# Head sums of the first layer: matmuls of 32 output columns on quarters of the PSUM partitions

### What is the reference?

```python
x = x + L0_xattn(layernorm(x), ctx)      # the stage of the change
# q = Wq t(x) + bq, k = Wk ctx + bk, v = Wv ctx + bv   (64 channels = 8 heads x 8)
# score[head, w, pos] = sum over the head's 8 channels of q[c, pos] * k[c, pos + w - 8]
# p = softmax over the 16 window positions w;  out = sum_w p * v[c, pos + w - 8];  Wo, bo
x = x + L0_ffn(layernorm(x))             # then three more pairs of attention and ffn
```

### Which lines change?

The summing matrix is now two blocks of 32 columns instead of eight of 128. Tile t writes the 32 PSUM partitions that begin at 32 x (t mod 4); tiles 0 to 3 start a quarter, tiles 4 to 7 add to it in its other 16 columns. So the heads lie in another order on the partitions, and the spreading matrix is rearranged to match. The number of matmuls, their moving operand and the semaphores stay.

```diff
-        E0, o = at("head_sum", [P, T, P], F32, o)
+        E0, o = at("head_sum", [P, 2, 32], F32, o)
...
                     for e in range(2):
-                        last = pe.matmul(ps[("y", "oT")[h]][:, :], E0[:, 2 * m + e, :], qk_prod[2 * m + e],
-                                         start=(m + e == 0), stop=(m + e == T // 2))
+                        t = 2 * m + e
+                        c = 32 * (t % 4)
+                        last = pe.matmul(ps[("y", "oT")[h]][c:c + 32, :], E0[:, t // 4, :], qk_prod[t],
+                                         start=(t < 4), stop=(t >= 4))
                     last.then_inc(sem("sum_mm"), 1)
...
-    head = np.zeros((P, T, P), f32)
+    head = np.zeros((P, 2, 32), f32)
+    spread = np.zeros((P, T, P), f32)
     for t in range(T):
-        head[c, t, t * 16 + c // 8] = 1.0
+        head[c, t // 4, t // 4 * 16 + c // 8] = 1.0
+        spread[t % 4 * 32 + t // 4 * 16 + c // 8, t, c] = 1.0
...
-        "head_spread": np.ascontiguousarray(head.transpose(2, 1, 0)),
+        "head_spread": spread,
```

### What did one profiled run look like?

One profiled execution on the slowest core, in us unless ns is written; L12 is line 12 of the kernel. 1 busy time (PEld: TensorE's weight loads), 2 busy tenths in 40 slices (PEclk: granted clock), 3 DMA queues, 4 the chain that ended last, 5 costly groups with the idle time before them and its releaser, 6 DMA issues.

```text
span 2138.9 us, 31850 instructions
## 1 busy us (share of the span) xinstructions
PE 2055.3 (96%) x11786; PEld 1735.8 (81%) x11786; DVE 1492.4 (70%) x2968; ACT 779.7 (36%) x1586; POOL 568.3 (27%) x435
## 2 busy tenths in 40 slices
PE   7978988999998899999999999899999999999998
PEld 3435667999986788888888888689999999999997
DVE  6778866777785567666666766766676666766685
ACT  2031034443343444444444444333333333333323
POOL 0017962110102223223223322322223222232212
PEclk9998999999996899999999999999999999999999
DMA  3001001100001011011001100101101011010001
GB/s 114 0 0 40 3 28 33 32 27 23 17 3 53 22 42 43 23 36 50 26 32 43 35 26 20 50 16 35 36 23 41 18 35 35 23 37 22 25 11 40
DMA packets 26712, 65.15 MB, mean 30 GB/s; under 512 B 4992, under 2 KB 6144, under 8 KB 26560
## 3 DMA queue, kind: packets, MB, share of 16 engines
q1 hardware_dynamic: 25472, 61.02, 8.8%
q10 hardware_dynamic: 1088, 2.10, 0.3%
HBM read 61.01 MB, written 2.10 MB: 30 GB/s over the span
## 4 chain that ended last, share of the span: by engine, by line
PE 91%; DVE 4%; issue 2%; ACT 1%; POOL 1%; DMA 0%; SPq 0%; DVEq 0%; POOLq 0%; ACTq 0%
PE ps_y L354 7%; PE ps_y L356 7%; PE ps_y L355 7%; PE ps_q L354 7%; PE ps_q L355 7%; PE ps_q L356 7%; PE ps_s L631 6%; PE ps_kv L356 6%; PE ps_kv L355 6%; PE ps_kv L354 6%; PE ps_qT L616 3%; PE ps_y L397 3%; PE ps_oT L397 3%; PE ps_oT L354 2%; PE ps_oT L356 2%
## 5 line engine op out<-in xcount | busy, mean ns | idle before, releaser
L1119 POOL TENSOR_TENSOR rnorm<-meansq,mhalf 128x5 f32<-128x5 f32 (+1 forms) x128 | 159.2, 1244 | 966.7 <-DVE meansq L1527 966.7
L1523 DVE TENSOR_REDUCE sumsq<-squares 128x5 f32<-128x640 f32 (+1 forms) x128 | 113.5, 887 | 290.1 <-ACT squares L917 290.1
L354 PE MATMUL ps_kv<-wqkv_hi,hT_hi 128*128 128x256 f32 (+1 forms) x1024 | 289.5, 283 | 5.7 <-DVE qk_hat L1542 5.7
L356 PE MATMUL ps_kv<-wqkv_hi,hT_lo 128*128 128x256 f32 (+1 forms) x1024 | 289.7, 283 | 0.0
L355 PE MATMUL ps_kv<-wqkv_lo,hT_hi 128*128 128x256 f32 (+1 forms) x1024 | 289.1, 282 | 0.0
L756 ACT ACTIVATE oT_hi<-ps_oT 128x512 fp32r<-128x512 f32 (+2 forms) x256 | 117.8, 460 | 442.7 <-PE ps_oT L356 441.6
L354 PE MATMUL ps_y<-wo_hi,oT_hi 128*128 128x512 f32 x608 | 255.5, 420 | 10.4 <-DVE oT_lo L1238 10.4
L354 PE MATMUL ps_q<-wqkv_hi,hT_hi 128*128 128x512 f32 (+1 forms) x640 | 248.0, 388 | 0.0
L355 PE MATMUL ps_q<-wqkv_lo,hT_hi 128*128 128x512 f32 (+1 forms) x640 | 246.1, 385 | 0.0
L356 PE MATMUL ps_q<-wqkv_hi,hT_lo 128*128 128x512 f32 (+1 forms) x640 | 245.7, 384 | 0.0
L356 PE MATMUL ps_y<-wo_hi,oT_lo 128*128 128x512 f32 x608 | 242.3, 398 | 0.0
(11 more groups left out here) (312 smaller groups left out, 4405.5 us busy)
## 6 DMA issues: line engine op xcount, KB each, us to landing
stage<-in_l_qkv SPq DMA_DIRECT2D x64, 384.0 KB, 3.0
stage<-in_l_o SPq DMA_DIRECT2D x36, 512.0 KB, 3.6
stage<-in_l_qkv SPq DMA_DIRECT2D x16, 288.0 KB, 2.8
x<-in_x ACTq DMA_DIRECT2D x4, 512.0 KB, 8.7
ctxn<-in_ctx SPq DMA_DIRECT2D x4, 512.0 KB, 10.8
ctxT<-in_ctxT SPq DMA_DIRECT2D x1, 2048.0 KB, 7.7
out_x<-x SPq DMA_DIRECT2D x8, 256.0 KB, 2.0
stage<-in_f_ar SPq DMA_DIRECT2D x4, 324.0 KB, 2.7
```

The costliest lines, as they stand in the source:

```text
L354: pe.matmul(out, sh, mh, start=(k == 0), stop=False)
L356: last = pe.matmul(out, sl, mh, start=False, stop=(k == n - 1))
L1119: pool.tensor_tensor(rs[:, 0:k], ms[:, 0:k], mhalf[:, 0:k], ALU.pow).then_inc(sem("rnorm"), 1)
L1523: dve.tensor_reduce(ss[:, 0:nq], sq[:, 0:nq * d].rearrange("p (h c) -> p h c", h=nq), AX.X, ALU.add)\
```

### How fast was the old version?

| | |
|---|---|
| time, median of 3 runs (lowest to highest) | 2143.27 us (2142.06 to 7172.89) |
| the profiled execution's own time | 2140.77 us |
| its span | 2138.9 us |
| TensorE matmuls busy | 2055.3 us, 96% of the span |
| TensorE weight loads busy | 1735.8 us, 81% |
| VectorE busy | 1492.4 us, 70% |
| ScalarE busy | 779.7 us, 36% |
| GpSimd busy | 568.3 us, 27% |
| head sums (L397), two banks of 128 records each | 56.3 + 56.2 us, 593 and 592 ns a record |

### What happened to the run time?

Change in run time: -1.3%.

The changed kernel took 2114.41 us (median of 4 runs, 2107.96 to 2118.2) against 2144.28 us of the kernel before (median of 4 runs). The ratio is 0.9865 with a 95% interval of 0.9848 to 0.9882; it leaves out one run of the kernel before that took 7172.89 us, and the median of the other three is 2143.27 us. So the change is worth about 29 us, 1.35%. The profiled execution took 2114.61 us, its span is 2112.8 us.

What follows compares the result with a forecast made beforehand. TensorE was taken to bound the head sums before, VectorE after: 64 x 1.15 + 15 x 0.60 = 82.6 us from 33.9, sums ending at 118.2 instead of 145.3. 2143.3 - 27 = 2116 us, 8 in 10 between 2111 and 2132.

Steps and rivals of the forecast that it cites:

- TensorE set the pace before: First layer's head sums, 35.2 to 145.2 us: TensorE busy for 109.99 of 110.00 us, 6.87 us a window.
- one narrower matmul gains nothing: Head-sum matmuls: their number and 512 moving columns stay, so a single matmul gains nothing; only running side by side can gain.
- VectorE sets the pace afterwards: Head-sum stage after the change: below about 5.2 us a window, VectorE's products set the pace.
- A window would cost TensorE about 3.4 us: Head-sum window: if only one tile's last record overlaps the next tile's first, about 8 x 0.43 = 3.4 us.
- The stage's sum: Head sums: products take 82.6 us from 33.9, ending at 116.5; last four records end at 118.2 instead of 145.3.
- The later stages move forward as a whole: Stages behind the head sums: they wait for the sums and move forward together, clock left at 0.75 right behind the stage.
- The smaller load lies off the path: Load of the summing matrix: its smaller size is off the path that sets the time; no gain was priced.

### Why was the prediction right, and where it was off?

The main cause is the overlap of matmuls that write different quarters of the PSUM partitions. With the 32-column matmuls all on one quarter the kernel took 2141.79 us against 2141.25 us of the kernel before, and a window of head sums 6.87 us as before; with neighbours on different quarters the kernel took 2114.41 us. In the trace two records of the changed kernel start within about 0.03 us of each other, and four cover 1.05 us instead of the 1.88 that a distance of 0.43 us would give. The Trainium skill states the rule behind it (page TensorEngine Tiling (Array Packing), section Tiling Modes, Key Properties: "Tiles operate independently"); the trace agrees.

Point by point:

- **TensorE set the pace before, and one narrower matmul gains nothing.** Right. A record takes 0.59 us in both kernels, and the kernel with all of them on one quarter gained nothing from its weight loads of about 110 ns instead of 190.
- **VectorE sets the pace afterwards, at about 5.2 us a window.** Right: 5.14 us. When three of the four products of a window were cut to 8 of the 512 positions, the window fell to 2.38 us and the kernel to 2070.75 us, so TensorE did not hold the stage.
- **A window would cost TensorE about 3.4 us if only neighbouring records overlapped.** Too cautious: with the products cut short TensorE passed a window in 2.38 us, 6.87 / 2.38 = 2.9 times as fast as before. It still waited 0.69 us a window for the one full product, so its own pace is that or better, and how much better isn't shown. The time doesn't hang on it, since both values lie below VectorE's pace. For three column tiles of 32 columns the Trainium skill gives a measured speedup of 2.38 times (page TensorE: Matmul & The Clock Gate, Part 3: Packing small matmuls); here four quarters with float32 operands came to 2.9 times at least.
- **The stage's sum, 84.3 us from the first product to the last record (33.9 to 118.2).** Measured 114.08 - 31.75 = 82.3 us, against 145.33 - 33.88 = 111.5 before: a gain of 29.1, where 27 was forecast. Three terms were too high. A product was priced at 8.04 / 7 = 1.15 us, from seven back to back in the kernel before, which spreads the last one's tail over all seven; with 1.22 us for one alone the distance of their starts is (8.04 - 1.22) / 6 = 1.14. Fifteen running maxima, each of which puts off the next product by 0.60 us, were counted, but the last one comes behind the last product (112.83 us, with the product begun at 111.69), so 14 count. And the last four records, which overlap too, take 1.08 us, not 1.7.
- **The later stages move forward as a whole.** Only in part. Right behind the stage the clock was 0.75 again, as assumed, and the timed median moved by about 29 us; but in the profiled execution, which took 2114.61 us and so lies at the median, 7 us of the 31 were lost again between the end of the first layer's attention and the first scores of the second layer, where the granted clock was 0.50 (1.2 GHz) for 10 us against 0.78 before. Part of the loss came back, and the spans differ by 26.1 us. So the forecast of 2116 us is close in part by luck: a stage that gained more than the 27 us forecast, and began 2.1 us sooner, was set against a loss that the forecast did not have. The change isn't shown to cause the loss: the kernel with all sums on one quarter, at the old pace, has the same 0.50 in the stretch that corresponds, and needs 206.7 us from the first subtraction of the maximum to the first scores, as the changed kernel does (206.8; 199.8 before). With the two tiles of each product on the same quarter, at the new pace, it was 200.3 us. So the new pace is found with and without the loss, and so is the old. What decides it in one execution wasn't found.
- **The smaller load lies off the path.** Not contradicted, and not settled. With the 512 KB load put back the kernel took 2114.51 us in one run, with its first matmul at 9.27 us; in kernels with the 32 KB load it started anywhere from 7.2 (the changed kernel) to 9.2 us.

### What carries over to other kernels?

A matmul of 32 columns took as long here as one of 128 (0.59 us a record); the gain lies in neighbours that write different quarters of the PSUM partitions, so lay out the results for that, and don't count on narrower operands alone. Before pricing such a change, find the pace of whoever feeds the matmuls: here the stage went from TensorE's 6.87 us a window only to VectorE's 5.14 us, and the 2.38 us or less that TensorE can do was out of reach. Price a run of back-to-back instructions by the distance of their starts, not by the total over the count.

### What did the runs show that was not expected?

- With VectorE relieved of most of the products, 16 records of 0.59 us each pass in 2.38 us, one every 0.15 us on average, where one quarter gives one every 0.43 us. Two quarters would need 16 x 0.43 / 2 = 3.4 us, so more than two worked side by side. And TensorE alone did not set even this pace: a product of 1.23 us and the 1.05 us of its four records follow each other on one buffer, and the next full product waits for both.
- The overlap where one product's records follow another's was enough: with both tiles of a product on one quarter the kernel took 2111.92 us, no slower than with neighbours apart.
- TensorE's gaps in the stage (65.25 us busy of 83.10) did not lower its granted clock, 1.00 throughout.
